# Probability-value product of a tower kernel: one pass per group of four batches in four column strips, row sums of all heads inverted in one tile, stage slots reset

## What was changed

- `pv` runs once per group. The values lie in slots 32 columns wide, one head's 16 columns filled and the rest zero, so that two heads share a strip of 32 output partitions and four strips fill the array. The result is already transposed (features by tokens). The sums come from the same transposed probabilities with 0/1 weights (`sel`), for all 32 heads of the group into one 128x96 tile.
- One reciprocal of 128x96 per group replaces four of 96x8; four products with 0/1 weights (`spread`) spread the inverses to 128x384; ScalarE copies the unnormalised result (`aU`, in place of the copy of `a2T`), VectorE multiplies once. The transposes `a2T` go away.
- The value bias is folded into the output bias once (`obr`); that bias enters `o` as one 512-wide product in place of four 128-wide ones.
- The transposes of the next batch now wait for ScalarE's copy of the one before, not for the division. `p2T` holds four batches.
- GpSimd gets 11 of the 24 units in place of 10, and many slots move. The 0/1 weights are set up at the start by GpSimd and VectorE.

```diff
-POOL_UNITS = (1, 3, 6, 8, 11, 13, 16, 18, 21, 23)
+POOL_UNITS = (2, 3, 5, 9, 11, 13, 17, 18, 20, 22, 23)
...
-PE_AT  "pv": (67, 71, 74, 76), "a2T": 80, "o": 82
+PE_AT  "pv": 77, "spread": 78, "o": 83
-DVE_AT "n2": 51, "hn": 58, "divide": (73, 76, 77, 82)
+DVE_AT "n2": 53, "hn": 56, "invert": 79, "a2T": 82
-POOL_AT "rsqrt1": 53, "h": 55
+POOL_AT "rsqrt1": 51, "h": 56
...
+            pool.iota(sel_f[:, :, :, :], [[-1, 2 * GB], [0, 4], [1, 2 * GB]], base=0, channel_multiplier=0,
+                      allow_small_or_imprecise_dtypes=True).then_inc(S["iota_ok"], 1)
+            for b in range(GB):
+                pool.iota(spread_f[:, b, :].rearrange("p (v s d) -> p v s d", v=4, s=2), [[32, 4], [1, 2], [0, HD]],
+                          base=2 * b, channel_multiplier=-1, allow_small_or_imprecise_dtypes=True)\
+                    .then_inc(S["iota_ok"], 1)
...
-                        for g, gp, gt in due(t, p, r, PE_AT["pv"][bb]):
-                            pe.wait_ge(S["p2T_ok"], GB * g + bb + 1)
-                            for hh in range(H):
-                                ins = pe.matmul(RB0[0:N, hh * (HD + 1):(hh + 1) * (HD + 1)], p2T[:, hh, :],
-                                                v2[:, bb, hh, :], start=True, stop=True)
-                            ins.then_inc(S["pv_ps"], 1)
...
                             if bb > 0:
-                                pe.wait_ge(S["a2_ok"], GB * g + bb)
+                                pe.wait_ge(S["p2T_ok"], GB * g + bb)
...
-                    for g, gp, gt in due(t, p, r, PE_AT["a2T"]):
-                        pe.wait_ge(S["a2_ok"], GB * g + GB)
-                        for bb in range(GB):
-                            ins = pe.transpose(cols(RB1, bb), a2[:, bb, :, :].rearrange("p h d -> p (h d)"),
-                                               ident[0:N, 0:N])
-                        ins.then_inc(S["a2T_ps"], 1)
+                    for g, gp, gt in due(t, p, r, PE_AT["pv"]):
+                        pe.wait_ge(S["p2T_ok"], GB * g + GB)
...
+                        for bb in range(GB):
+                            for i in range(2):
+                                for v in range(4):
+                                    pe.matmul(RB0[32 * v:32 * v + 32, 0:N], sel[:, 2 * bb + i, :],
+                                              p2T[:, bb, 2 * v + i, :], start=(bb == 0 and i == 0),
+                                              stop=(bb == GB - 1 and i == 1))
+                            for i in range(2):
+                                for v in range(4):
+                                    ins = pe.matmul(cols(RB1, bb)[32 * v:32 * v + 32, :], v2[:, bb, 2 * v + i, :],
+                                                    p2T[:, bb, 2 * v + i, :], start=(i == 0), stop=(i == 1))
+                        ins.then_inc(S["pv_ps"], 1)
+                    for g, gp, gt in due(t, p, r, PE_AT["spread"]):
+                        pe.wait_ge(S["rd2_ok"], g + 1)
+                        for bb in range(GB):
+                            ins = pe.matmul(cols(RB0, bb), spread[:, bb, :], rd2[:, :], start=True, stop=True)
+                        ins.then_inc(S["spread_ps"], 1)
                     for g, gp, gt in due(t, p, r, PE_AT["o"]):
                         pe.wait_ge(S["a2T_ok"], g + 1)
-                        for bb in range(GB):
-                            pe.matmul(tokv(RB0)[:, bb, :], cols(a2T, bb), Bc("ow"), start=True, stop=False)
-                            ins = pe.matmul(tokv(RB0)[:, bb, :], ones1[:, :], Rw("ob", 1), start=False, stop=True)
+                        if peeled(g) and g == 0:
+                            pe.wait_ge(S["ob_ok"], 1)
+                        pe.matmul(tokv(RB0), ones1[:, :], obr[:, :].unsqueeze(1).to_broadcast([1, GB, D]),
+                                  start=True, stop=False)
+                        for bb in range(GB):
+                            ins = pe.matmul(tokv(RB0)[:, bb, :], cols(a2T, bb), Bc("ow"), start=False, stop=(bb == GB - 1))
...
-                        for g, gp, gt in due(t, p, r, DVE_AT["divide"][bb]):
...
-                            dve.reciprocal(rd2[bb % 2][:, :], o[:, :, HD]).then_inc(S["rd2_ok"], 1)
-                            dve.wait_ge(S["rd2_ok"], n)
-                            dve.tensor_tensor(a2[:, bb, :, :], o[:, :, 0:HD],
-                                              rd2[bb % 2][:, :].unsqueeze(2).to_broadcast([N, H, HD]), ALU.mult)\
-                                .then_inc(S["a2_ok"], 1)
...
+                    for g, gp, gt in due(t, p, r, DVE_AT["invert"]):
+                        dve.wait_ge(S["pv_ps"], g + 1)
+                        dve.reciprocal(rd2[:, :], RB0[:, 0:N]).then_inc(S["rd2_ok"], 1)
+                    for g, gp, gt in due(t, p, r, DVE_AT["a2T"]):
+                        dve.wait_ge(S["spread_ps"], g + 1)
+                        dve.wait_ge(S["aU_ok"], g + 1)
+                        dve.tensor_tensor(a2T[:, :], aU[:, :], feat(RB0), ALU.mult).then_inc(S["a2T_ok"], 1)
```

More of the change, by code:

```diff
@@ L51 @@
 BUF = 8
[L54 to L63, removed]
+PE_AT = {"xT": -21,
+         "qk": -18,
+         "v": -13,
+         "p1T": 27,
+         "aT": 28,
+         "wo": 32,
+         "n1T": 36,
+         "f1": (37, 39),
+         "f2": 42,
+         "r2": 43,
+         "hnT": 55,
+         "q2k2": 56,
+         "v2": 57,
+         "s2": (61, 63, 67, 71),
+         "p2T": (66, 68, 73, 75),
+         "pv": 77,
+         "spread": 78,
+         "o": 83,
+         "xfT": 87,
+         "lg": 89,
+         "rank": 93}
@@ new lines @@
+ACT_AT = {"xT": -19,
+          "qk": -17,
+          "v": -11,
+          "exp1": 25,
+          "aT": 30,
+          "x1T": 38,
+          "relu": (40, 42),
+          "hnT": 56,
+          "q2k2": 58,
+          "v2": 61,
+          "exp2": (66, 67, 72, 76),
+          "p2T": (70, 72, 75, 77),
+          "aU": 78,
+          "xfT": 90,
+          "row": 91,
+          "gexp": 95,
+          "pT": 29}
+DVE_AT = {"x0": -21,
+          "nmax": 27,
+          "rs1": 28,
+          "r1": 36,
+          "n1": 39,
+          "r2T": 48,
+          "stats1": 49,
+          "n2": 53,
+          "stats2": 54,
+          "hn": 56,
+          "mean": (38, 50, 55, 89),
+          "shift": (67, 69, 74, 76),
+          "invert": 79,
+          "a2T": 82,
+          "h2": 87,
+          "xf": 91,
+          "router": 95,
+          "place": 99}
@@ L65 @@
+POOL_AT = {"gather": -23,
+           "bo": -8,
+           "p1n": 30,
+           "rsqrt0": 41,
+           "rsqrt1": 51,
+           "h": 56,
+           "rsqrt2": 60,
+           "kx": 65,
+           "rsqrt3": 91,
+           "lzero": 95,
+           "scatter": 109}
 EDGE_AT = {"chunk": (4, 7, 10, 13, 16, 19, 31, 34), "last": 35, "gather": 37, "rows": 40, "rows_out": 45,
            "product": 43, "parts": 48, "turn": 46, "spread": 51}
-DEPTH = max(s for table in (PE_AT, ACT_AT, DVE_AT, POOL_AT) for s in table.values() if isinstance(s, int)) // R
+DEPTH = max(max(s) if isinstance(s, tuple) else s for table in (PE_AT, ACT_AT, DVE_AT, POOL_AT)
+            for s in table.values()) // R
@@ L156, in tower @@
         k2T = sb("k2T", [128, GT])
-        v2 = sb("v2", [N, GB, H, HD + 1])
+        v2 = sb("v2", [N, GB, H, 2 * HD])
+        sel_f = sb("sel_f", [N, 2 * GB, 4, 2 * GB])
+        sel = sb("sel", [N, 2 * GB, 32])
+        spread_f = sb("spread_f", [128, GB, D])
+        spread = sb("spread", [128, GB, D])
+        obr = sb("obr", [1, D])
+        aU = sb("aU", [128, GT])
         kx = sb("kx", [128, GB, HH, N])
@@ L160, in tower @@
         p2 = [sb(f"p2_{i}", [N, H, N]) for i in range(2)]
-        p2T = sb("p2T", [N, H, N])
-        rd2 = [sb(f"rd2_{i}", [N, H]) for i in range(2)]
-        a2 = sb("a2", [N, GB, H, HD])
+        rd2 = sb("rd2", [128, N])
         a2T = sb("a2T", [128, GT])
@@ L209, in tower @@
         eprod = edge_buf[:, 2, :]
+        p2T = edge_buf[:, :, :].rearrange("p i n -> p (i n)").rearrange("p (b h m) -> p b h m", b=GB, h=H)
         w1s = ring[:, 0:RING // 2, :].rearrange("p a n -> p (a n)")[:, 0:E * FF]
@@ L257, in tower @@
         pos_ps = QP[0:N, GT:GT + D]
+        v2_own = v2[:, :, :, :].rearrange("p b h d -> p b (h d)")
+        v2_own = v2_own.rearrange("p b (v q) -> p b v q", v=4)
+        v2_own = v2_own[:, :, :, 0:4 * HD].rearrange("p b v (s d) -> p b v s d", d=HD)[:, :, :, 0:4:3, :]
         def cols(t, b):
@@ L268, in tower @@
             q2_ps q2_ok k2_ps k2_ok v2_ps v2_ok kx_ok s2_ps nm2_ok p2_ok e2_ok p2T_ps p2T_ok pv_ps
-            rd2_ok a2_ok a2T_ps a2T_ok o_ps h2_ok row_ok xf_ok xfT_ps xfT_ok lg_ps lg_ok chosen lzero_ok gexp_ok ginv_ok
+            rd2_ok a2T_ok aU_ok spread_ps sel_ok ob_ps ob_ok o_ps h2_ok row_ok xf_ok xfT_ps xfT_ok lg_ps lg_ok chosen lzero_ok gexp_ok ginv_ok
             gate_ok rank_ps posv_ok placed pos_ok cnt_ok
@@ L377, in _ @@
             pool.memset(mhalf[:, :], -0.5).then_inc(S["consts"], 1)
```

(52 more changed lines are left out.)

## The program it belongs to

```python
B, N, D = 64, 96, 128; H, HD = 8, 16; E = 8
# token stage: h = layer_norm(x + softmax(sum_d scale_d * tanh(q_i + k_j)) @ v @ Wo + bo), then a 512-wide feed-forward
q, k, v = (x @ q_w.T + q_b), (x @ k_w.T + k_b), (x @ v_w.T + v_b)      # reshaped to (b, n, H, HD)
scores = jnp.einsum('bnhd,bmhd->bhnm', q, k) / jnp.sqrt(jnp.float32(HD))
attn = jax.nn.softmax(scores + col_bias.T[None, :, None, :], axis=-1)
out = jnp.einsum('bhnm,bmhd->bnhd', attn, v).reshape(b, n, d)
h = h + (out @ o_w.T + o_b)
# expert stage: top-1 router over 8 experts, h = h + gate * (relu(xf @ W1[e] + b1[e]) @ W2[e] + b2[e])
```

## Where the time went without the edit

| what | value |
| --- | --- |
| time, median of 3 | 1170.67 us (1170.16 to 1170.73) |
| profiled execution: time, span | 1171.89 us, 1170.1 us |
| PE, DVE, ACT, POOL busy, share of the span | 87%, 78%, 73%, 71% |
| chain that ended last | PE 44%, DVE 18%, ACT 14%, issue 13%, POOL 5% |
| granted TensorE clock, mean | 0.895 |
| one add of a unit, L989 on VectorE and L415 on GpSimd, mean | 1741 ns, 2791 ns |
| first add of a unit, last add on VectorE (L989), start | 23.7 us, 897.2 us |
| first reduction (L642) of three windows in the chain, start | 459.76, 515.11, 572.41 us |

### Profiler output for the unedited kernel

How to read it: one execution, slowest core, us unless ns; L and a number is a source line. 1 busy time by engine, 2 the same in 40 slices (tenths; PEclk the granted TensorE clock), 3 DMA queues, 4 the chain that set the end, 5 groups by cost and what they waited for, 6 DMA issues and landing times.

```text
span 1170.1 us, 23300 instructions
## 1 busy us (share of the span) xinstructions
PE 1023.6 (87%) x7900; PEld 602.2 (51%) x7901; DVE 907.2 (78%) x1869; ACT 850.8 (73%) x1170; POOL 834.6 (71%) x620
## 2 busy tenths in 40 slices
PE   2776799899999899999999999999999888559996
PEld 1122345454545455554545454545554565458995
DVE  4997888989888989898989797979897644345553
ACT  2897697888889888988898878788888422025553
POOL 6777697888888887978797978787876432134443
PEclk9888698989899899989998979899999965569998
DMA  5100000000000000000000000000000500033331
GB/s 153 68 21 8 1 8 1 8 15 8 15 8 15 8 15 9 15 8 14 9 17 9 17 5 16 5 18 8 12 15 1 158 14 10 10 101 93 87 92 37
DMA packets 23263, 33.02 MB, mean 28 GB/s; under 512 B 4992, under 2 KB 16770, under 8 KB 23174
## 3 DMA queue, kind: packets, MB, share of 16 engines
q1 hardware_dynamic: 15766, 17.51, 5.1%
q0 software_dynamic: 7408, 14.23, 4.7%
HBM read 20.09 MB, written 12.16 MB: 28 GB/s over the span
## 4 chain that ended last, share of the span: by engine, by line
PE 44%; DVE 18%; ACT 14%; issue 13%; POOL 5%; DVEq 3%; DMA 1%; ACTq 0%; POOLq 0%; SPq 0%
PE bank L642 14%; ACT ring L533 7%; PE rb_banks L761 5%; DVE ring L989 4%; PE bank L723 4%; PE rb_banks L787 3%; PE rb_banks L800 2%; PE rb_banks L799 2%; ACT hT L582 2%; POOL ring L415 2%; DVEq L1161 2%; ACT p L537 1%; PE bank L702 1%; PE bank L814 1%; DVE ytmp L1169 1%
## 5 line engine op out<-in xcount | busy, mean ns | idle before, releaser
L533 ACT ACTIVATE ring<-ring 128x1536 f32<-128x1536 f32 x384 | 551.3, 1479 | 8.1 <-DVE ring L989 8.1
L415 POOL TENSOR_TENSOR ring<-kS,qS 128x1536 f32<-128x1536 f32 x160 | 444.7, 2791 | 45.5 <-PE bank L642 44.8
L989 DVE TENSOR_TENSOR ring<-kS,bank 128x1536 f32<-128x1536 f32 x224 | 387.0, 1741 | 3.3
L642 PE MATMUL bank<-ring,scale_win 128*32 128x384 f32 x3072 | 346.4, 553 | 46.6 <-ACT p L537 32.6
L642 PEld LDWEIGHTS bank<-ring,scale_win 128*32 128x32 f32 x3072 | 75.8, 116 | 174.2 <-issue 83.7
L612 ACT ACTIVATE hbT<-bank,pack_b_sb 128x128 f32<-128x128 f32 x224 | 64.0, 369 | 75.7 <-PE bank L862 72.5
L761 PEld LDWEIGHTS rb_banks<-v,p2T 96*96 96x96 f32 x1024 | 102.0, 179 | 30.6 <-ACT p2T L595 22.5
L761 PE MATMUL rb_banks<-v,p2T 96*96 96x17 f32 x1024 | 106.0, 247 | 7.3 <-ACT p2T L595 6.6
L507 POOL DMA_INDIRECT out<-yout,rin x56 | 55.3, 988 | 74.9 <-DVE yout L1172 72.1
L491 POOL DMA_INDIRECT sorted_rows<-row,posu x64 | 61.7, 965 | 42.2 <-issue 24.0
L595 ACT ACTIVATE p2T<-rb_banks 96x768 f32<-96x768 f32 x64 | 51.5, 804 | 44.1 <-PE rb_banks L787 44.1
(11 more groups left out here) (195 smaller groups left out, 1634.4 us busy)
## 6 DMA issues: line engine op xcount, KB each, us to landing
rin<-sorted_rows SPq DMA_DIRECT2D x56, 129.0 KB, 2.1
edge_buf<-edge_keys SPq DMA_DIRECT2D x8, 384.0 KB, 3.1
ring<-w1m SPq DMA_DIRECT2D x1, 2048.0 KB, 8.4
ring<-w2m SPq DMA_DIRECT2D x8, 256.0 KB, 6.8
sorted_rows<-padrow POOLq DMA_DIRECT2D x1, 1032.0 KB, 12.5
emb_in<-emb,tok_g POOLq DMA_INDIRECT x64, 3.0
sorted_rows<-row,posu POOLq DMA_INDIRECT x64
pack_b_sb<-pack_b SPq DMA_DIRECT2D x1, 969.5 KB, 8.5
```

Of the source, the lines that this page charges most:

```text
L415: pool.tensor_tensor(ring[:, r % RING, :].rearrange("p (c b j) -> p c b j", c=4, b=GB), kS[p][:, :].rearrange("p (b j) -> p b j", b=GB).un ...
L533: act.activation(ring[:, r % RING, :], ring[:, r % RING, :], ACT.Tanh).then_inc(S["tanh_ok"], 1)
L642: ins = pe.matmul(SC[32 * c:32 * c + 32, 0:GT], scale_win[:, 31 - r:63 - r], ring[:, r % RING, c * GT:(c + 1) * GT], start=(r == 0), stop= ...
L989: dve.tensor_tensor(ring[:, r % RING, :].rearrange("p (c b j) -> p c b j", c=4, b=GB), kS[p][:, :].rearrange("p (b j) -> p b j", b=GB).uns ...
```

## Timing with the edit

Change in run time: -2.7%.

The changed kernel takes 1138.3 us (median of four, 1135.12 to 1142.69). Its ratio to the kernel before is 0.9733, with a 95% interval of 0.9699 to 0.9768. The profiled execution spans 1138.3 us, against 1170.1 us.

The account below looks back on a forecast made before the run. The prediction took TensorE to bound the steady part, with GpSimd limiting the gain: 7 us from windows and 8 us from the drain, less 2 us of set-up, made 13 us less, 1157 us, range 1135 to 1178.

Parts of the forecast that it names:

- TensorE bounds the windows before: Steady part of the kernel before: TensorE busy 49.48 of 52 us, VectorE, ScalarE and GpSimd each 5 to 7 us free.
- TensorE gains 0.8 to 3.4 us per group: TensorE's list: old products, transposes and output product go, strips, spread and new output product come; net 0.8 to 3.4 us.
- the strip instruction: New product on TensorE: 128 instructions of 96 columns, 24 ns possible, seldom faster than 44 ns; estimated 3.2 to 5.8 us.
- GpSimd with its eleventh unit holds the window: GpSimd per window: 48.7 us busy, about 4 us of gaps, 2.79 us for the unit; 55.5 us or a little more.
- Windows get about 0.5 us shorter, 7 us in all: Windows: about 0.5 us shorter, 7 us in all, because GpSimd's waits shrink but do not vanish.
- The drain gives about 8 us: After the last window: four serial rounds of product and division per group fall away, about 8 us by estimate.
- the set-up costs 2: At the kernel's start: the set-up was expected to cost about 2 us.
- The other side: Windows: full GpSimd keeps about 1.5 us of waits, windows grow to 57 us, kernel takes 1178 us; chance of slower 0.24.

## Afterwards

### Why the forecast had the direction and the limit right, and the size wrong

The main cause of the measured outcome, 31.8 us less, is time taken off TensorE's list, which set the length of a window, until GpSimd's list set it. The windows gave 21.0 us and the drain 9.4 us.

- *TensorE bounds the windows before.* Right, and shown by runs. In the old order, the shorter output product alone (the bias in one product in place of four, 1.0 us less per group) brought the kernel to 0.9776 of its time. With the same product and 1.04 us of TensorE work put back, the ratio was 0.9932: about 18 us returned for 16.6 us of work. The other 8 us stayed gained with a list as long as before, while the granted clock over eleven windows was 0.96 in place of 0.93. The forecast has no term for the clock; that it is the reason for the 8 us is not shown.
- *TensorE gains 0.8 to 3.4 us per group.* Too low. The trace after shows 3.7 us: the product went from 5.8 to 2.64 us, the output product from 3.1 to 2.07 us, the transposes of 0.45 us went away and the spreading costs 0.96 us. The mis-sized term is the strip instruction: 25 to 45 ns were assumed, because small instructions elsewhere seldom followed faster than 44 ns, and 128 of them took 20.6 ns each.
- *GpSimd with its eleventh unit holds the window.* Right, and shown: one GpSimd operation of 1.28 us per group left out brought the changed kernel to 1117.27 us, one of 1.27 us added to 1153.3 us. On the other hand 1.0 us of TensorE work per group given back (the old output product) left it at 1143.93 us, with an interval that overlaps that of the change. The limit is not the change's alone: with the new output product in the old order GpSimd's adds, with ten units, led the chain of waits too, and windows took 54.4 us.
- *Windows get about 0.5 us shorter, 7 us in all.* This is the step that failed: they got 1.6 us shorter, 56.7 to 55.1 us, 21.0 us over thirteen windows. Three sizes were off. The window before was taken from three windows in the trace before, 56.3 us, while thirteen average 56.7. GpSimd's busy time was scaled up from one full stretch of 52 us to 48.7 us, while the 620 us around it hold 47.7 us per window; with 2.79 us for the unit, and the 4 us of gaps around its transfers, that gives 54.5 us in place of 55.5, and 55.1 were measured. And its waits were expected to shrink only in part: in 209 us those for ring buffers fell from 6.6 to 1.2 us and the one for VectorE's n2 from 5.7 to 0.1 us.
- *The drain gives about 8 us, since four serial rounds of product and division per group fall away; the set-up costs 2.* The sizes are about right, 9.4 us and 1.3 us (the first add starts at 25.0 us in place of 23.7). The reason given for the drain isn't enough. With the new product in the old order the drain took 114.2 us, as long as before, and 108.7 us with the inversion five slots behind the product; the changed kernel with the old output product took 109.0 us for it, and with the new one 104.8. So the rounds alone give nothing without slots that fit, and the right size is in part luck.
- *The other side: GpSimd keeps its waits, windows grow to 57 us and the kernel takes 1178 us.* It didn't come. By the forecast's own terms it is about 1174 us: 13 windows of 0.7 us more, 8 us less in the drain, 2 us of set-up. But the change could have been slower. With the new order alone the kernel before took 1186.55 us in the fastest of its executions, and with the new product in the old order 1225.17 us. In that last run VectorE stood 7.2 us per window in front of the inversion, which came two slots behind the product. These runs show that the new product needs more than the old slots and the old ten units to gain; which slots matter is shown for the distance to the inversion alone (five slots behind the product: 1188.71 us).

What stays open: why ten units in the new order gave 1210.75 us is read from VectorE's waits (5.2 us per window in front of the inversion), not tested by itself. Whether ten units with slots that fit them would beat the change is untested, though the windows of 54.4 us point that way. And the changed kernel's 1.6 us per window could not be shared out between product and output product, since either reaches about the same limit.

### What to carry to other kernels

When one engine's list sets the period, add up the next engine's list over many periods, not over one full stretch, with the gaps that no wait explains: the difference of the two is the gain that can be had, and half a microsecond of error in it is most of the forecast. In a pipeline through a ring, look after every change of stages at the distance between a stage and the one on another engine that it waits for: here two slots cost 7.2 us per window in front of the inversion and five slots 1.7 us, while other waits grew. Before rebuilding a product, look for small ones on the bounding engine: here one bias product in place of four shortened the windows by 2.3 us, more than the whole change, though not the drain.

### What the runs showed of the hardware

Column strips ran side by side. Four full 128x128 instructions of 384 columns took 1.49 us, 373 ns each (start to start), and eight 32-column strips of the same length 0.78 us, 97 ns each; with 96 columns a strip took 20.6 ns, its weight load included. The Trainium skill, page "TensorE: Matmul & The Clock Gate", section "Part 3: Packing small matmuls — row/col tiling", says that matmuls with different tile positions run concurrently in one array; the trace agrees, with 3.8 times.

The clock: in the kernel before, the granted clock behind the alternating output and bias products was 0.50 between 542 and 544 us, the lower of the two levels (1.2 GHz), although the rows show TensorE busy throughout:

```profile
542.00:544.00 2.00, 2.00 (x15) 0.59 (x8) 1.97 (x6) 0.00 (x0) 2.00 (x3) 0.50 0.00 0
```

The 16 reductions took 2.79 us there. This came in 5 of the 11 windows between 230 and 850 us. Behind the stage of equal length with the output products done twice the clock was 1.0, and they took 1.50 us in every window. In the changed kernel with the old output product the same pairs were followed by 8 reductions in 0.85 us in every window, so the pairs alone don't bring it about; what does, stays open.

A cast of 96x4 elements on VectorE took 1.53 us and ended with GpSimd's add that ran beside it; in the drain, with no add beside it, it took 0.17 us. The timeline of VectorE after, during the windows and in the drain:

```profile
501.96 1.53 DVE L1198 CAST posu<-posf 96x4 uint32<-96x4 f32 x1
...
989.19 0.17 DVE L1198 CAST posu<-posf 96x4 uint32<-96x4 f32 x1
```

and of GpSimd:

```profile
497.91 5.55 POOL L488 TENSOR_TENSOR ring<-kS,qS 128x1536 f32<-128x1536 f32 x2
```

The cast ended at 503.49 us and the second of the two adds at 503.46 us. The Trainium skill, page "SBUF — State Buffer", section "Who interferes with whom", says that a cast or tensor_scalar in a two-port mode and a GpSimd instruction take an exclusive lock on shared ports and that the later one waits for the whole of the other; the two ends agree, though no row shows in which mode the cast ran. Between 230 and 850 us the cast took 2.67 us on average before and 1.21 us after, and one of the four operations of hn 0.35 us before and 0.91 us after, so with the change this wait moved rather than went away.
